# One cast a step, lighter fifth steps, and the layer norm's scaling moved to ScalarE

### What is the reference?

```python
xn = _layernorm(x)                                   # over 1024 features
# recurrent part
xz = einsum('bld,ed->ble', xn, in_proj_w)            # 2048 channels
x_, z = silu(conv4(first half)), silu(conv4(second half))
dtr, Bm, Cm = split(x_proj_w @ x_)                   # 64, 16, 16
delta = softplus(dt_proj_w @ dtr + dt_proj_b)
h = exp(delta * A) * h + (delta * x_) * Bm           # along l, 16 states a channel
y = sum_n(h * Cm) + D * x_
s = out_proj_w @ concat(y, z)
# mixture of experts, on the same xn
w = top2(sigmoid(xn @ gate_W)), made to sum to 1
f = sum_e w_e * (gelu(xn @ W1_e + b1_e) @ W2_e + b2_e) + shared expert
out = x + s * silu(f)
```

### What was edited?

- The scaling of tiles 12 to 31, one VectorE instruction a tile in gap 2, becomes an Identity activation on ScalarE with scale rstd and bias -mean*rstd, ahead of the copies of the transposes. VectorE makes the bias for two tiles at once. The statistics stay where they were.
- The casts are spread: 2 to 8 one a step in steps 1 to 7, 0 and 1 in step 8 as before, 9 to 14 one a step in steps 9 to 14, 15 and 16 in step 15, 17 in step 16. A cast to HBM now walks halves of rows (128 rows of 2048 elements, twice) instead of halves of the rows' range (64 rows of 4096 elements, two interleaved).
- The 54 pieces behind the first are spread over steps 10 to 43 with a weight of 1 for steps whose number is 4 modulo 8, and 2 for the others. Step 20 gets none (2 before), step 28 gets 1 (2 before).
- The diagonal weights of output tile 0 (`dve_dg(dve, 0)`) are made in gap 0 of step 45 instead of gap 2 of step 44.

```diff
--- before.py
+++ after.py
@@ -27,8 +27,8 @@
 PRO_PAIRS = 5
 PIECE_FROM, PIECE_TO = 9, 44
 TILE_FROM = 45
-CAST_AT = {4: [2], 5: [3], 6: [4], 7: [5], 8: [0, 1], 9: [6, 7], 10: [8, 9], 11: [10, 11], 12: [12, 13],
-           13: [14], 14: [15], 15: [16, 17], 22: [18], 26: [19]}
+CAST_AT = {1: [2], 2: [3], 3: [4], 4: [5], 5: [6], 6: [7], 7: [8], 8: [0, 1], 9: [9], 10: [10], 11: [11],
+           12: [12], 13: [13], 14: [14], 15: [15, 16], 16: [17], 22: [18], 26: [19]}
 
 
 class Counts:
@@ -60,6 +60,17 @@
     _, known = build_nc(L, None)
     nc, _ = build_nc(L, known)
     return nc
+
+
+def spread_light(count, first, last):
+    share = [1 if s % 8 == 4 else 2 for s in range(first, last)]
+    where, k = {}, 0
+    for i, s in enumerate(range(first, last)):
+        upto = -(-count * sum(share[:i + 1]) // sum(share))
+        where[s] = ([k] if upto > k else [], list(range(k + 1, upto)))
+        k = upto
+    assert k == count, (k, count)
+    return where
 
 
 def spread(count, first, last):
@@ -179,6 +190,7 @@
         sbuf("bst", (128, 4 * 12), F32, st_r)
         sbuf("mv", (128, 4 * 2), F32, st_r)
         sbuf("rstd", (128, 4), F32, st_r)
+        sbuf("nmr", (128, 4), F32, st_r)
         sbuf("rsc", (128, 80), F32, st_r)
         sbuf("rv", (128, 80), F32, st_r)
         sbuf("rv2", (128, 80), F32, st_r)
@@ -244,7 +256,7 @@
         def psb(name):
             return ps[name][:, :].bitcast(BF16)
 
-        rest = spread(NPC - 1, PIECE_FROM + 1, PIECE_TO)
+        rest = spread_light(NPC - 1, PIECE_FROM + 1, PIECE_TO)
         pieces = {PIECE_FROM: ([0], [])}
         for k in rest:
             pieces[k] = tuple([j + 1 for j in half] for half in rest[k])
@@ -283,7 +295,7 @@
             return "P6" if t < 2 * PRO_PAIRS or t % 2 == 0 else "P3"
 
         def at_nrm(t):
-            return at("nrm", t)
+            return at("nrm", t) if t < 12 else at("nrma", t)
 
         def x_columns(t):
             if t < 4:
@@ -1039,6 +1051,16 @@
             act.activation(sb["rstd"][:, o:o + 2], sb["rstd"][:, o:o + 2], AF.Exp,
                            scale=-0.5).then_inc(*up("rse", 1, i))
 
+        def act_norm(act, t):
+            o = t % 4
+            act.wait_ge(*at("nmr", t // 2))
+            if t >= 12:
+                act.wait_ge(*at_scat(t - 12))
+            act.activation(sb["xn"][:, (t % 12) * 1024:(t % 12 + 1) * 1024],
+                           sb["xf"][:, o * 1024:(o + 1) * 1024], AF.Identity,
+                           bias=sb["nmr"][:, o:o + 1], scale=sb["rstd"][:, o:o + 1]
+                           ).then_inc(*up("nrma", t))
+
         def act_xt(act, i):
             for t in (2 * i, 2 * i + 1):
                 act.wait_ge(*at("xtr", t))
@@ -1263,6 +1285,10 @@
                 act_tile(act, t)
 
         def act_filler_b(act, s):
+            for i in pairs_of(s):
+                if i >= 6:
+                    act_norm(act, 2 * i)
+                    act_norm(act, 2 * i + 1)
             for i in pairs_of(s):
                 act_xt(act, i)
             for j in piece_items(s, 1):
@@ -1355,6 +1381,15 @@
                         sb["bst"][:, o:o + 12].rearrange("p (a b) -> p a b", a=2)
                         ).then_inc(*up("bag", t))
 
+        def dve_nmr(dve, i):
+            o = 2 * i % 4
+            dve.wait_ge(*at("rse", 1, i))
+            if i >= 8:
+                dve.wait_ge(*at_nrm(2 * i - 3))
+            dve.scalar_tensor_tensor(sb["nmr"][:, o:o + 2], apv(sb["mv"], o * 2, [[2, 2]]), -1.0,
+                                     sb["rstd"][:, o:o + 2], ALU.mult, ALU.mult
+                                     ).then_inc(*up("nmr", i))
+
         def dve_norm(dve, t):
             o = t % 4
             dve.wait_ge(*at("rse", 1, t // 2))
@@ -1727,17 +1762,16 @@
                 dve_stats(dve, 2 * i + 1)
             if s == 10:
                 dve_table_b(dve)
+            if s == TILE_FROM:
+                dve_dg(dve, 0)
 
         def dve_gap2(dve, s):
             for i in pairs_of(s):
-                dve_norm(dve, 2 * i)
-                dve_norm(dve, 2 * i + 1)
+                dve_nmr(dve, i)
             if batch_at(s) is not None:
                 dve_route_b(dve, batch_at(s))
             if s == 9:
                 dve_table_a(dve)
-            if s == TILE_FROM - 1:
-                dve_dg(dve, 0)
             for t in tile_items(s - 1, 1):
                 dve_tile(dve, t)
 
@@ -1871,9 +1905,9 @@
                 e = k // 2 - 1
                 nm = ("w1", "w2")[k % 2]
                 gp.dma_start(out=ap[nm + "_d"][e * 128:(e + 1) * 128, 0:4096].rearrange(
-                                 "(a r) b -> r a b", a=2),
+                                 "r (a b) -> a r b", b=2048),
                              in_=ap["w_" + nm][e * 128:(e + 1) * 128, :].rearrange(
-                                 "(a r) b -> r a b", a=2)).then_inc(*up16("cw_" + nm, e))
+                                 "r (a b) -> a r b", b=2048)).then_inc(*up16("cw_" + nm, e))
             elif k < 20:
                 h = k - 18
                 gp.dma_start(out=ap["wo_d"][:, h * 4:(h + 1) * 4, :],
```

### Where does the old version spend its time?

How to read it: one execution, slowest core, us unless ns; L and a number is a source line. 1 busy time by engine, 2 the same in 40 slices (tenths; PEclk the granted TensorE clock), 3 DMA queues, 4 the chain that set the end, 5 groups by cost and what they waited for, 6 DMA issues and landing times.

```text
span 2286.5 us, 26740 instructions; the slowest of 8 cores (2234.6 to 2286.5 us)
## 1 busy us (share of the span) xinstructions
PE 1521.2 (67%) x7866; PEld 759.4 (33%) x8005; DVE 1969.5 (86%) x1287; ACT 1560.7 (68%) x2332; POOL 953.2 (42%) x357
## 2 busy tenths in 40 slices
PE   5653443345775768677778778875658787767856
PEld 3421222123433435344434435442223233222322
DVE  5778999994995997899799999997869888899896
ACT  3653544454985889788989899887465766666552
POOL 1080534810001056557577776670423332324431
PEclk9775666677887889899889999998878898878878
DMA  9895548898677233946354324631666545566543
GB/s 195 254 167 98 156 142 177 214 119 156 125 140 222 79 111 112 192 160 143 98 168 165 127 82 139 191 99 63 201 184 173 148 111 143 149 162 155 134 102 91
DMA packets 201263, 334.22 MB, mean 146 GB/s; under 512 B 100824, under 2 KB 127960, under 8 KB 193954
## 3 DMA queue, kind: packets, MB, share of 16 engines
q1 hardware_dynamic: 147282, 186.08, 28.3%
q0 software_dynamic: 37728, 117.35, 25.8%
q10 hardware_dynamic: 16112, 29.07, 3.4%
HBM read 329.88 MB, written 114.12 MB: 194 GB/s over the span
## 4 chain that ended last, share of the span: by engine, by line
PE 28%; DVE 23%; issue 19%; ACT 16%; DMA 7%; POOL 3%; SPq 1%; ACTq 1%; DVEq 1%; POOLq 0%
PE P L366 27%; DVE W L1611 12%; ACT dA L1157 6%; DVE W L1638 4%; DMA xT<-xnt_d 3%; DVE W L1655 2%; ACT yo L1181 2%; DMA w2b<-w_d,ixw 1%; ACT L1157 1%; POOL xg L1896 1%; DVE bst L1350 1%; SPq L403 1%; POOL xs_d L1889 1%; DVE delta L1618 1%; ACT xzh L1088 1%
## 5 line engine op out<-in xcount | busy, mean ns | idle before, releaser
L1611 DVE TENSOR_TENSOR_SCAN W<-dA,W 128x2055 bf16<-128x2055 f32 x256 | 1132.1, 4432 | 21.4 <-DVE W L1638 14.9
L1157 ACT ACTIVATE dA<-delta,aneg 128x512 f32<-128x512 f32 x1024 | 653.8, 711 | 162.9 <-DVE W L1611 146.9
L366 PE MATMUL P<-W,idb 128*128 128x512 bf16 x1010 | 269.3, 425 | 118.2 <-DVE W L1655 117.5
L1638 DVE TENSOR_TENSOR W<-u,Bb 128x8192 bf16<-128x8192 bf16 x64 | 282.7, 4417 | 9.0 <-DMA Bb<-bc_d 9.0
L1655 DVE TENSOR_TENSOR W<-W,Cb 128x8192 bf16<-128x8192 bf16 x64 | 283.2, 4425 | 7.8 <-DVE hcar L1648 2.0
L1896 POOL DMA_INDIRECT xg<-xs_d,ixx x78 | 269.5, 3455 | 23.8 <-issue 22.6
L1896 POOL DMA_INDIRECT y<-y_d,ixy x64 | 209.6, 3275 | 107.5 <-PE P L366 86.5
L1889 POOL DMA_INDIRECT xs_d<-xn,ixs x64 | 182.3, 2848 | 168.0 <-DVE base L1461 150.0
L366 PE MATMUL P<-wo,yzt 128*128 128x512 bf16 x939 | 236.0, 410 | 5.9 <-ACT yzt L1227 4.6
L366 PE MATMUL P<-xw,wic 128*128 128x512 bf16 (+1 forms) x944 | 211.2, 374 | 2.5 <-DMA wic<-wic_d 0.9
L366 PE MATMUL P<-w2a,hT 128*128 128x512 bf16 x517 | 140.3, 414 | 92.3 <-ACT yo L1181 82.6
(11 more groups left out here) (182 smaller groups left out, 2095.1 us busy)
## 6 DMA issues: line engine op xcount, KB each, us to landing
wic<-wic_d SPq DMA_DIRECT2D x112, 384.0 KB, 6.4
y_d<-yo ACTq DMA_DIRECT2D x55, 512.0 KB, 3.1
xf<-x SPq DMA_DIRECT2D x32, 512.0 KB, 8.9
Bb<-bc_d SPq DMA_DIRECT2D x8, 2048.0 KB, 13.2
Cb<-bc_d SPq DMA_DIRECT2D x8, 2048.0 KB, 14.2
w_d<-w_w POOLq DMA_DIRECT2D x16, 1024.0 KB, 28.1
yzt<-yz_d SPq DMA_DIRECT2D x28, 512.0 KB, 5.2
xo<-x POOLq DMA_DIRECT2D x28, 512.0 KB, 6.9
```

The lines of the kernel that those rows point to most:

```text
L366: return pe.matmul(out, lhsT, rhs, start=first, stop=last, skip_group_check=True)
L1157: op = act.activation(apv(sb["dA"], ((k % 3) * 4 + m) * WS + 1, [[1, T]]), sb["delta"][:, (s % 2) * T:(s % 2 + 1) * T], AF.Exp, scale=sb[" ...
L1611: dve.tensor_tensor_scan(w, apv(sb["dA"], (k % 3) * 4 * WS, [[1, 4 * WS - 1]]), w, 0.0, ALU.mult, ALU.add).then_inc(*up("sc", k))
L1638: dve.tensor_tensor(apv(sb["W"], (s % 2) * NST * WS + 2, [[WS, NST], [1, T]]), apv(sb["u"], (s % 2) * T, [[0, NST], [1, T]]), apv(sb["Bb"] ...
```

### What were the times without the change?

| | |
|---|---|
| time, median of 3 runs | 2278.7 us (2272.87 to 2290.4) |
| profiled execution, its own time | 2288.01 us |
| its span on the slowest core | 2286.5 us (cores: 2234.6 to 2286.5) |
| VectorE busy | 1969.5 us, 86% |
| ScalarE busy | 1560.7 us, 68% |
| TensorE matmuls busy | 1521.2 us, 67% |
| GpSimd busy | 953.2 us, 42% |
| granted TensorE clock, mean | 0.829 of full speed |

### What was expected?

VectorE, 86% busy, was taken as the clock. Terms of 14.5 + 13 + 22 - 3 + 8 = 54 us, of which 45 were kept because some would become other waits, gave 2234 us, range 2205 to 2264.

### Did it help?

Run time went up by 11.0%.

The kernel after takes 2536.07 us (median of 4 runs, 2526.28 to 2570.5) against 2283.52 us (2272.87 to 2290.4): a ratio of 1.1096, 95% interval 1.1025 to 1.1168, so 11% slower. All eight cores are slow alike (2478.6 to 2538.5 us). Medians and ranges here are over all executions of a kernel, while ratios and intervals leave out those that were slower than its others, most of them with one die's cores at a lower granted clock.

What follows compares the result with a forecast made beforehand.

Steps and rivals of the forecast that it cites:

- a cast's price: GpSimd's DMA queue: six casts in 75 us, so 12.5 us each.
- the way to the other side: Casts' new order of pieces: slower landing crowds out loads of steps 1 to 3 and 16; two 30 us stalls, 2290 us.
- The norm on ScalarE: Tiles 12 to 31: 16 us off VectorE, 14.5 net of ten small operations; no price expected on ScalarE.
- The weights of output tile 0: Last stage: VectorE's 13.1 us wait for a transfer goes when they are made one step later; 13 us gain.
- the two terms: The norm's 14.5 us net and the 13 us of tile 0's weights, both off VectorE.
- The stall near 520 us: Load of xT issued at 489.5 us: two fewer casts ahead land it some 25 us sooner; 22 us gain counted.
- The stall at step 16: A 22 us stall that meets the same two casts and one more; 3 us loss.
- The lighter fifth steps: Pieces leave steps 20 and 28, where the tail copy waited 10.9 and 13.1 us; half moves elsewhere, 8 us gain.
- the forecast 45 us: Whole kernel: gain kept from the 54 us sum, as some turns into other waits.

### Why was the prediction wrong?

**The main cause.** 2234 us were forecast, 45 fewer than before, and the kernel took 2536.07 against 2283.52. The change rewrote the walk of the expert weights' casts (the DMAs of GpSimd's queue that turn them from float32 to bfloat16) from 64 rows by two halves to two halves by 128 rows. With that, a cast of 1 MB landed in 50.0 us instead of 28.1, GpSimd stood 656.7 us in front of its casts, and the first gather of the routed experts, which waits for all of them, started at 1005 us instead of 692; TensorE then sat 160 us in one piece, during most of which the 16 DMA engines together were only 14% busy, about two engines' worth. With the old walk put back and all the rest of the change kept, the kernel took 2280.25 us; with the new walk alone in the kernel before, 2656.37 us. With the rows as leading dimension and the halves behind them it took 2275.15 us, and with four parts leading instead of two, 2282.59 us in one run, at 32.7 us a cast though its pieces are half as long as with two. So it is the leading dimension of two, over which the transfer is shared out, and not the shorter pieces. VectorE's waits for others add up to 487.4 us (mean of eight cores) in the kernel after, and to 235.5 with the old walk; these 252 us are nearly all of the 256 between the two times.

**The step that failed.** The prediction took a cast's price, 12.5 us of a queue's time, from the kernel before and kept it for the kernel after, though the access pattern was part of the diff. In its sum the new walk stood at nothing. Measured, one such cast followed another after 42 us even with nothing beside it. The prediction counted where the casts were issued and how many stood in front of a load, and gave the new order of pieces one sentence, as the way to the other side, with 2290 us. The direction of that sentence was right (slower casts that crowd out later work) and its size was not: it priced two stalls of 30 us, and the measured ones were 161 us in front of the first gather, 53 us behind the late shared weights and 37 at step 16. Of these the first two are the walk's; the third is nearly the same with the old walk (36.4 us against 29.4, means of eight cores). It missed that all casts are issued by one program on GpSimd, and each held back the next, so that slow casts add up along it: sixteen of them, 42 to 69 us apart, reach far past the step at which the gather is needed.

**The norm on ScalarE: right for VectorE's work, with a small price missed.** 14.5 us off VectorE were forecast. VectorE's scaling fell from 24.1 to 9.1 us and the ten small operations cost 1.2 us, so 13.8. (The forecast took the row's 15.0 us for part of the twenty tiles; it is all of them, so its 16 was 1 us too high.) ScalarE's price was 23.2 us, 1.23 us a tile against VectorE's 0.81; no price on the path was forecast for it, which missed: VectorE then waited 5.0 us for the routing's exponentials, where no such wait is seen before (mean of eight cores, with these parts alone as well).

**The weights of output tile 0: the wait went, and much of it came back.** The wait of 13.1 us is in none of the kernels with the change. With the norm and this part alone the kernel took 2267.59 us, 18 us less than before by the ratio of 0.9921 (0.9856 to 0.9986, so 3 to 33 us), where the two terms promised 27.5. By the mean of the eight cores, VectorE's other waits in 1570 to 1700 us rose from 17.6 to 25.7 us: 8 of the 13 us came back, most of it as waits for the first output tiles' matmuls (10.7 us against 3.5).

**The stall near 520 us: right, and more.** A gain of 22 us was forecast for two fewer casts in front of a load of xT. With the new schedule and the old walk the tail copy's waits from 480 to 640 us fell from 28.7 to 1.2 us, mean of eight cores.

**The stall at step 16: mis-sized.** 3 us of loss were forecast for one more cast beside the window load; with the new schedule and the old walk it grew from 16.2 to 29.4 us, 13 us of loss.

**The lighter fifth steps: wrong.** 8 us of gain were forecast from pieces that leave steps 20 and 28, where the tail copy waited 24 us in all, with the reason that half moves elsewhere (half would be 12). From 800 to 1570 us, waits of the tail copy are 46.1 us before and 50.0 with the lighter steps (old walk), and 45.8 where the norm and the weights moved and the pieces stayed as before. Behind the two steps the waits fell as hoped, from 11.5 and 12.9 us to 0.0 and 3.2. But in five other steps (24, 33, 36, 40 and 43) they rose by 3 to 8 us each, some 24 in all: not half moved elsewhere but all. Two kernels that differ in the pieces alone (old walk, old schedule of the casts) took 2299.43 us with the lighter steps, ratio to before 1.0024 (0.9925 to 1.0123), and 2267.59 without, 0.9921. The intervals overlap, so that the lighter steps cost time is likely but not shown.

**Where the forecast 45 us went.** With the old walk, VectorE's waits for others add up to 235.5 us, mean of eight cores, against 230.7 before; only its own work is less, by 13 us (1956.8 against 1969.5 on the slowest core). The differences by stretch: 480 to 640 us -27.5; 640 to 800 +13.2; 110 to 480 +21.0; 800 to 1700 -2.4, in which 13.0 of the weights' wait went and 10.6 of others came; 0.4 for the rest. Of the +21.0, 10.0 are waits for loads of x (0.5 before, 10.5 after; 1.5 with the old schedule of the casts, so the early casts bring them), 5.0 the waits for the routing's exponentials, and 6.5 the tail copy of step 1, which already varies in the kernel before between 8 and 22 us from core to core and reached 29 us with the old schedule too. What sets that one stays open; no run isolated it. So even without the walk, 2234 us would have been too low: the change is worth 0.4% then (ratio 0.996, 0.9925 to 0.9996).

### What carries over to other kernels?

An access pattern's leading dimension is part of a DMA's price even when the bytes stay the same: before a rearrangement, check that its leading dimension still spreads over the engines, and never carry a transfer's time over to another pattern. When one queue's program issues transfers in order, add their times up along it and compare the end with the step that needs the last one; with four parts in front GpSimd stood still for 400 us and the kernel's one run was no slower than before, with two parts the kernel lost 11%. Removing one wait of an in-order engine pays only as far as the next wait: here, with the old walk, the waits' total stayed nearly the same (235.5 us against 230.7) while the largest of them moved.

### What did the runs show that I had not expected?

The queue's packets rose from 37728 to 68448 with the two-part walk and to the same 68448 with four parts, 1920 more for each of the 16 casts (30720 / 16). Most are tiny: the page counts 28672 more packets under 512 B with two parts (129496 against 100824) for 0.11 MB more data, some 4 bytes in each, and 24576 more with four parts (125400). That is 1792 and 1536 a cast, or 128 times 14 and 128 times 12, and 14 and 12 are the engines that a split over two or four leaves out of 16. The numbers fit that split; what the packets carry no run shows. The kernels with 64 or 128 rows in front don't have them (37728 and 36960).

GpSimd's instruction for such a cast is short (1.1 us), but the next cast to HBM starts only 42 us later, about when the one before has landed (42.1 us at the shortest). With the old walk a second cast follows within a microsecond or so. Scatters behind a two-part cast start 0.27 us after it, and the shared expert's weights went out 17 us after one, so not everything is held back; but GpSimd works in order, and whatever stands behind the next cast waits with it. Why the next cast waits no run shows. With the two-part walk the queue's share of the 16 engines' span didn't rise (22.0% against 25.8%): the summary of busy time shows nothing of a transfer that is slow because most engines take no part in it.
